# Shifted due times by kind of job, engine-wise patience, and the query/key split as four jobs, in a transformer block whose order of work is planned at build time

### What is the reference?

```python
# x: (16, 1024, 256); 16 heads of 16; one modulation (sa, ca, ga, sb, cb, gb) for each of the 16 samples
ga = (2 * (ga >= 0) - 1) * jnp.maximum(jnp.abs(ga), 0.25)        # gb the same
h = _layernorm(x) * (1 + ca) + sa
x = x + ga * attention(h)       # q, k, v, o projections; scores/4 + ALiBi slopes*(k-q), causal, softmax
h = _layernorm(x) * (1 + cb) + sb
x = x + gb * ffn(h)

def ffn(x):                     # I = 704
    gate = fp4_linear(x, w_gate)
    y = fp4_linear(x, w_up)
    return fp4_linear(jax.nn.silu(gate) * y, w_down)

def fp4_linear(x, w):           # both quantised to the E2M1 grid in blocks of 16, scale = max|x|/6
    return fp4_quant_dequant(x) @ fp4_quant_dequant(w).T
```

### Which lines change?

Four things are changed in the plan, and with them the order of jobs on every engine. Each job's due time gets an offset by engine and kind (`SHIFT`, in us). The span of starts that counts as "now" is set by engine (`PATIENCE`, in place of 0.05 us for all). The kinds `N2` and `LR` (the reciprocal square roots on VectorE) join those that the model keeps apart from GpSimd's work. The split of a q or k part is four jobs in place of one, so that other GpSimd jobs may be placed between its steps. The instructions are the same ones; only their order, the PSUM banks they use, and so the counts they wait for, can differ.

```diff
-    APART = ("LN", "XR", "XQ", "HR", "HQ", "N3", "SM", "WQ", "QROW")
+    APART = ("LN", "XR", "XQ", "HR", "HQ", "N2", "N3", "LR", "SM", "WQ", "QROW")
+
+    SHIFT = {"ACT CO": 2.0, "ACT GA": -16.0, "ACT T": -2.0, "ACT U": -7.0, "DVE DN": -4.0, "DVE HQ": 11.0, "DVE LN": 11.0,
+             "DVE N2": 4.0, "DVE N3": 10.0, "DVE S": -7.0, "DVE XR": -32.0, "PE DN": 1.0, "PE GA": 16.0, "PE O": 11.0,
+             "PE T": -5.0, "PE TR": -1.0, "PE U": 6.0, "PE XT": -15.0, "POOL FOLD": 4.0, "POOL HIGH": 3.0,
+             "POOL MID": -11.0, "POOL MUL": 1.0, "POOL RES": 15.0, "POOL REST": -2.0, "POOL WG": 3.0, "POOL XQ": 9.0,
+             "SP FROW": 4.0, "SP MOVE": 5.0, "SP OUT": -8.0, "SP RBC": 12.0, "SP TOP": -11.0, "SP XIN": 17.0}
+
+    PATIENCE = {"ACT": 0.3, "DVE": 0.05, "PE": 0.05, "POOL": 0.3, "SP": 0.8}
...
+        due += self.SHIFT.get(engine + " " + event[0], 0.0)
         self.jobs[engine, event] = (cost, due, [a for a in after if a], lag, ring, takes, lock, banks)
...
-                rank = (max(t, start + 0.05), due)
+                rank = (max(t, start + self.PATIENCE.get(key[0], 0.0)), due)
...
-            p.add("POOL", ("SPL", b, u), 6.5, due, ("ACT", ("U", b, u, 0)), ("ACT", ("U", b, u, 1)),
+            p.add("POOL", ("HIGH", b, u), 1.1, due, ("ACT", ("U", b, u, 0)), ("ACT", ("U", b, u, 1)),
                   ("POOL", ("SPL", b, u - 1)) if u else ("POOL", ("SPL", b - 1, 3)), *free)
+            p.add("POOL", ("REST", b, u), 2.2, due, ("POOL", ("HIGH", b, u)))
+            p.add("POOL", ("MID", b, u), 1.1, due, ("POOL", ("REST", b, u)))
+            p.add("POOL", ("SPL", b, u), 2.2, due, ("POOL", ("MID", b, u)))
...
-                    if kind == "SPL":
-                        split(b, e[2])
+                    if kind in ("HIGH", "REST", "MID", "SPL"):
+                        u = e[2]
+                        dst, src, done = parts[PART_SLOT[u]], qk[u % 2], b * 4 + u + 1
+                        if kind == "HIGH":
...
+                            nc.gpsimd.tensor_scalar(dst[:, 0, :], src, 1.0, 1.0, ALU.mult, ALU.mult).then_inc(high_done, 1)
+                        elif kind == "REST":
+                            pool.wait_ge(high_done, done)
+                            nc.gpsimd.tensor_tensor(src, src, dst[:, 0, :], ALU.subtract).then_inc(rest_done, 1)
+                        elif kind == "MID":
+                            pool.wait_ge(rest_done, done)
+                            nc.gpsimd.tensor_scalar(dst[:, 1, :], src, 1.0, 1.0, ALU.mult, ALU.mult).then_inc(mid_done, 1)
+                        else:
+                            pool.wait_ge(mid_done, done)
+                            nc.gpsimd.tensor_tensor(dst[:, 2, :], src, dst[:, 1, :], ALU.subtract).then_inc(split_done, 1)
```

More of the change, by code:

```diff
@@ L957, in _ @@
             nc.gpsimd.memset(wdT[:, FC - 1, :], 0.0).then_inc(pad_clear, 1)
[L959 to L976, removed]
             def run():
@@ L980, in run @@
                     kind, b = e[0], e[1]
-                    if kind == "SPL":
-                        split(b, e[2])
+                    if kind in ("HIGH", "REST", "MID", "SPL"):
+                        u = e[2]
+                        dst, src, done = parts[PART_SLOT[u]], qk[u % 2], b * 4 + u + 1
+                        if kind == "HIGH":
+                            if u == 3:
+                                for g in (0, 1):
+                                    pool.wait_ge(part_in[0, g], b * 96 + 96)
+                            elif b:
+                                old = (3, 1, 2)[u]
+                                for g in (2 * (old // 2), 2 * (old // 2) + 1):
+                                    pool.wait_ge(part_in[old, g], b * 96)
+                            pool.wait_ge(a_free, max(in_a["U", b, u, hf] for hf in range(2)))
+                            nc.gpsimd.tensor_scalar(dst[:, 0, :], src, 1.0, 1.0, ALU.mult, ALU.mult).then_inc(high_done, 1)
[8 more added lines that the diff above has]
+                            nc.gpsimd.tensor_tensor(dst[:, 2, :], src, dst[:, 1, :], ALU.subtract).then_inc(split_done, 1)
                     elif kind == "OB":
```

### What does the profiler show before the change?

One profiled execution on the slowest core, in us unless ns is written; L12 is line 12 of the kernel. 1 busy time (PEld: TensorE's weight loads), 2 busy tenths in 40 slices (PEclk: granted clock), 3 DMA queues, 4 the chain that ended last, 5 costly groups with the idle time before them and its releaser, 6 DMA issues.

```text
span 3881.4 us, 57828 instructions
## 1 busy us (share of the span) xinstructions
PE 3570.4 (92%) x21300; PEld 1882.3 (48%) x21300; DVE 3109.8 (80%) x6061; ACT 1902.2 (49%) x3471; POOL 1285.0 (33%) x918
## 2 busy tenths in 40 slices
PE   5999999999999999999999999999999999999967
PEld 2334454544555554455544555455455545444435
DVE  9888779788887878879787887878878787877745
ACT  2455545455554545545445444554545454554521
POOL 5214234142332414324242332514334242332223
PEclk7899999999999999999999999999999999999988
DMA  7251323332342331333332242332333233232000
GB/s 125 35 95 34 67 48 53 61 48 49 55 66 49 59 57 35 65 55 52 57 55 48 49 70 48 56 60 38 60 56 58 49 61 52 39 61 39 20 25 11
DMA packets 158188, 205.51 MB, mean 53 GB/s; under 512 B 44036, under 2 KB 98004, under 8 KB 157908
## 3 DMA queue, kind: packets, MB, share of 16 engines
q1 hardware_dynamic: 157908, 201.82, 30.7%
HBM read 63.78 MB, written 17.89 MB: 21 GB/s over the span
## 4 chain that ended last, share of the span: by engine, by line
PE 68%; DVE 15%; ACT 9%; issue 3%; DMA 3%; SPq 3%; POOL 0%; POOLq 0%; ACTq 0%; DVEq 0%
PE banks L690 12%; PE banks L713 10%; PE banks L673 10%; PE banks L800 7%; PE banks L823 7%; PE banks L807 7%; ACT arena L874 6%; DVE banks L1103 3%; PE banks L738 3%; PE banks L781 3%; PE banks L769 3%; SPq L561 2%; DMA sums<-oT 2%; PE banks L816 2%; PE banks L676 2%
## 5 line engine op out<-in xcount | busy, mean ns | idle before, releaser
L874 ACT ACTIVATE arena<-banks 128x512 f32<-128x512 f32 (+1 forms) x2432 | 1274.4, 582 | 1008.1 <-PE banks L676 597.0
L1103 DVE CUSTOM_DVE_ANT_0 banks<-banks,mask 128x640 f32<-128x640 f32 (+3 forms) x1024 | 1033.3, 1043 | 123.7 <-PE banks L713 115.1
L673 PE MATMUL banks<-qa,ka 105*128 105x512 bf16 (+3 forms) x3072 | 817.0, 329 | 119.9 <-ACT arena L874 100.2
L713 PE MATMUL banks<-ka,qa 102*128 102x512 bf16 (+3 forms) x3072 | 753.0, 331 | 38.6 <-DVE top L1103 18.6
L690 PE MATMUL banks<-arena,va 128*17 128x512 f32 (+3 forms) x6144 | 643.7, 493 | 18.8 <-ACT arena L874 15.2
L673 PEld LDWEIGHTS banks<-qa,ka 105*128 105x128 bf16 x3072 | 279.7, 97 | 684.4 <-ACT arena L874 436.0
L1008 POOL TENSOR_TENSOR hid<-hid,tm 128x704 f32<-128x704 f32 x128 | 214.6, 1677 | 727.5 <-DVE hid L1077 727.5
L1101 DVE TENSOR_REDUCE top<-banks 128x2 f32<-128x768 f32 (+3 forms) x384 | 387.6, 1040 | 79.8 <-PE banks L718 75.8
L713 PEld LDWEIGHTS banks<-ka,qa 102*128 102x128 bf16 x3072 | 260.0, 99 | 379.0 <-DVE top L1103 106.6
L823 PE MATMUL banks<-wdT,hqT 128*128 128x256 f32 x1536 | 368.4, 391 | 2.8 <-ACT hqT L917 2.8
L1022 POOL TENSOR_TENSOR xr<-xr,delta 128x256 f32<-128x256 f32 x128 | 103.7, 810 | 675.7 <-DVE delta L1219 675.7
(11 more groups left out here) (146 smaller groups left out, 4703.8 us busy)
## 6 DMA issues: line engine op xcount, KB each, us to landing
qa<-parts SPq DMA_DIRECT2D x384, 128.0 KB, 4.5
ka<-parts SPq DMA_DIRECT2D x384, 128.0 KB, 5.2
xa<-in_x SPq DMA_DIRECT2D x16, 1024.0 KB, 9.9
rsumT<-rsum_dram SPq DMA_DIRECT2D x64, 256.0 KB
onT<-oT SPq DMA_DIRECT2D x256, 64.0 KB, 4.3
xr<-in_x SPq DMA_DIRECT2D x64, 256.0 KB, 2.7
out_x<-xr SPq DMA_DIRECT2D x64, 256.0 KB, 2.2
ffn_rows<-rows_dram SPq DMA_DIRECT2D x16, 384.0 KB, 7.3
```

The costliest lines, as they stand in the source:

```text
L673: mm = pe.matmul(ps[:, m * w:(m + 1) * w], ka[g][0:KT, h, kt * P:(kt + 1) * P], qa[g][0:KT, h, q0:q0 + w], start=heads < G, stop=heads == ...
L713: mm = pe.matmul(ps[:, at:at + z - a], qa[g][0:KS, h0 + m, qt * P:(qt + 1) * P], ka[g][0:KS, h0 + m, a:z], start=qt > 0, stop=qt == 0 or h ...
L874: nc.scalar.activation(probs[:, s % P_SLOTS, j * heads:(j + 1) * heads, 0:w], ps[:, 0:heads * w].rearrange("p (h q) -> p h q", h=heads), A ...
L1103: nc.vector.tensor_tensor_reduce(out=ps, in0=ps, in1=mask[:, S - w:S], scale=1.0, scalar=MASKED, op0=ALU.add, op1=ALU.max, accum_out=tops) ...
```

### What were the times without the change?

| What | Value |
|---|---|
| time, median of 3 | 3885.8 us (3885.79 to 3888.7) |
| profiled execution's own time | 3883.77 us |
| its span | 3881.4 us |
| PE (matmuls) busy | 3570.4 us, 92% |
| DVE (VectorE) busy | 3109.8 us, 80% |
| ACT (ScalarE) busy | 1902.2 us, 49% |
| POOL (GpSimd) busy | 1285.0 us, 33% |
| chain that ended last | PE 68%, DVE 15%, ACT 9%, issue 3%, DMA 3%, SyncE's queue 3% |

### Faster or slower?

The kernel now needs 1.6% less time.

The changed kernel takes 3824.2 us (median of 4, 3820.9 to 3828.0) against 3885.8 us: ratio 0.9838, 95% interval 0.9826 to 0.9851, so 1.6% faster. The profiled execution took 3827.99 us; its span is 55.2 us shorter than that of before.

A forecast was written before the change was run, and what follows sets the result against it. PE was taken to bound the kernel, so only its idle time could shrink. From 3885.8 us, 20 us for the steady part and 5 us for the ends were subtracted: about 3861 us, range 3810 to 3905 us.

The forecast's parts named there:

- the ends: Fixed head and last feed-forward part, outside 400 to 3600 us: fewer jobs compete there, so a gain of 5 us.
- The steady part: From 400 to 3600 us: the shifts gain a fifth of PE's 105 us of waits for ScalarE and VectorE, about 20 us.
- The split is off the path, GpSimd is a third busy: GpSimd's split: ScalarE waited for it only 7.6 us in two waits, so it was held to be off the path.
- The rival: On PE: gate matmuls held back, exponentials forward bunch scores; waits for ScalarE add 44 us, about 3930 us; slower: 0.25.
- The four-job split: On GpSimd: making the split four jobs gives at most a few us.

### Why was the prediction right in direction and too small?

The prediction was 3861 us, 25 us less than before, with a range of 3810 to 3905 us. Measured were 3824.2 us, 61.6 us less. The direction and the range were right, the size was not.

**The main cause.** The shifted due times carry the change. With the shifts alone the kernel took 3831.0 us; with everything but the shifts it took 3954.8 us, 67 us more than before. The new order takes away most of PE's waits for ScalarE's exponentials in the steady batches, 2 to 13 (103 us before, 5.6 us after), and shortens both ends. Of the 55.2 us by which the profiled span fell, 15.1 us are from twelve steady batches, 15.6 us from setup and the first two batches, 24.5 us from the last two and the last feed-forward part (the tail).

**The term that was mis-sized: the ends, 5 us forecast, some 30 to 40 us measured.** The prediction held that a fixed head and a last feed-forward part, where fewer jobs compete, leave little to gain. With all outside batches 2 to 13 counted as ends they gave 40.1 us. With the prediction's own bounds, 400 and 3600 us, carried over to the kernel after by the count of transposed scores, they gave about 32 us. From the last attention matmul to the end PE was busy 95.55 us of 160.1, so the time there is that of a chain with waits in it. With the gate matmuls of the last batch alone due 16 us later (and the first batch's transposed scores 5 us earlier) the tail was 149.7 us in place of 160.1; with the whole change it is 148.1. PE there makes a tile's up-projection ahead of the next tile's gate, and its waits ahead of the transposes, one in each of four pairs of tiles, fall from 25.0 to 15.6 us. At the start, the same run showed that the earlier transposed scores alone give nothing (4.7 us won in the first attention period, 7.1 us lost in the second); the shifts together give 15.3 us there, and which of them does it is open. The other three parts lengthen the setup, from 111.7 to 128.3 us.

**The steady part, 20 us forecast, 15 us measured (23 us by the prediction's bounds): right in size, but by luck, as two larger effects cancel.** The prediction took a fifth of 105 us of waits. In truth the waits for the exponentials nearly vanished, and waits for VectorE came up: 113 us in batches 2 to 13, up to 3.9 us at a time, where before they were 27 us. With GpSimd's split cut to 8 of 1024 columns (part of the computation left out) and the orders untouched, the kernel after took 3664.1 us, 160 us less, and a steady batch 218.4 us in place of 230.4. The same cut gave the kernel before 12.6 us. So the new order could give PE much more than it does. In batches 2 to 13 the thin split took 94 us from PE's idle time (134 to 40) and 49 us from its busy time (2631 to 2582).

**"The split is off the path, GpSimd is a third busy": this step failed.** In PE's waits of these batches GpSimd is not named, so the list of waits does not show it. It shows in the length of VectorE's instructions. The rows of VectorE in batches 2 to 13 (line, instruction, count, busy us, mean ns, idle before), before:

```profile
L1103 DVE CUSTOM_DVE_ANT_0 banks<-banks,mask 128x1024 f32<-128x1024 f32 x192 | 232.8, 1243 | 28.0 <-PE banks L713 26.6
L1191 DVE SCALAR_TENSOR_TENSOR xb<-xb,rs,ffn_rows 128x256 f32<-128x256 f32 x96 | 42.3, 482 | 1.7
L1076 DVE TENSOR_SCALAR tm<-tm 128x512 f32<-128x512 f32 x48 | 20.5, 427 | 1.7
```

and after:

```profile
L1116 DVE CUSTOM_DVE_ANT_0 banks<-banks,mask 128x1024 f32<-128x1024 f32 x192 | 231.9, 1254 | 45.4 <-PE banks L725 45.4
L1204 DVE SCALAR_TENSOR_TENSOR xb<-xb,rs,ffn_rows 128x256 f32<-128x256 f32 x96 | 92.5, 1003 | 1.7
L1089 DVE TENSOR_SCALAR tm<-tm 128x512 f32<-128x512 f32 x48 | 63.7, 1327 | 1.7
```

These two instructions, which read SBUF alone, grew from 482 to 1003 ns and from 427 to 1327 ns; the maxima, which read one of their operands from PSUM, stayed at 1243 and 1254 ns. Not every instruction on SBUF grew: the multiplication that scales the hidden part (`hid`, 128x704) was stretched before (1134 ns, 912 with the split cut there) and takes 886 ns after. The new order moved the clashes and added to them: the thin split took 77 us from VectorE's busy time in the kernel before, 175 us in the kernel after. The Trainium skill's page "SBUF — State Buffer", section "SBUF: two separate sides", says that VectorE and GpSimd share one pair of SBUF ports as an exclusive lock: a GpSimd instruction, and a VectorE instruction in a two-port mode or with two SBUF inputs (the latter only against a GpSimd instruction that reads SBUF), hold it for the whole instruction, and the other waits. The trace agrees for the normalisation, whose instructions have two SBUF inputs: two pairs of them took 3.27 and 4.71 us and ended 0.26 and 0.27 us after a GpSimd instruction that reads SBUF, where a pair beside an idle GpSimd took 0.88 us. In which mode the second instruction, with one SBUF input, ran, the trace does not show.

That it is GpSimd's activity and not a wait for the split's results was tested. With the results released early on 8 columns, and GpSimd then busy for at least as long on spare buffers, the kernel took 3778.4 us, so 114 of the 160 us came back. The other 46 us stay unexplained. The long wait for the maxima's banks did not return in that run (17.4 us, against 64.1 with the change and 18.8 with the split cut), so for this wait the cause is read from the timeline and from the cut split alone.

Nor is GpSimd the only thing that can hold the steady batches at 230 us. With the shifts alone they took 230.6 us each while VectorE was busy 2228 us, 127 us less than with the whole change: there VectorE's reciprocal waited for a DMA ahead of the maxima, and PE waited 61.2 us for these. The other three parts put one hold-up in place of another.

**Part of the give-back is the clock.** A wait of 3.9 us was followed, 1.0 us later, by 3.4 us at a granted 0.50, and a wait of 2.56 us by 3.4 us at 0.50. The steady batches have 92.2 us at that level with the change, as many with the shifts alone, 3.4 us before, and none with the split cut. As an estimate, 92.2 us of busy time at half rate would be 46 us at the full one; measured, PE's busy time is 49 us less with the split cut.

**The rival, that bunched scores make PE wait oftener for ScalarE and the time comes to 3930 us, did not come about:** these waits all but went. Without the shifts the kernel did take 3954.8 us, near the rival's time, but not by its mechanism: the transposed scores' waits for the exponentials were 68.1 us in batches 2 to 13, against 75.7 us before.

**The four-job split, forecast at a few us:** its own worth cannot be told here, as no run has it alone. Added to the shifts, the three other parts bring 3831.0 to 3824.2 us, within the overlap of the two intervals; without the shifts they cost 67 us. What they do hangs on the order around them.

### What carries over to other kernels?

When a change reorders work, size the head and the tail from their own idle time, by the chain that bounds them; here setup, the first two and last two batches and the tail were 28% of the span (1101.6 of 3881.4 us) and gave 40 of 55 us. Before an engine is called off the path for its low busy share, compare the mean times of the same instructions on the engine that works beside it: a growth of busy time with an equal count can be a wait that no list of waits names. And look at the longest waits as well as at their sum: here PE's idle time in the steady batches fell from 148 to 134 us, but its waits grew longer, and the time at half clock rose from 3.4 to 92.2 us.

### What did the runs show of the hardware?

- Between VectorE and GpSimd the cost of running together was large: with the split cut to 8 columns a steady batch fell from 230.4 to 218.4 us, with VectorE's busy time in batches 2 to 13 down from 2355.0 to 2180.0 us. With GpSimd's work put back on buffers that nobody else reads, VectorE was busy 2335.5 us and 114 of the 160 us came back. In a kernel where TensorE is 93% busy I had not expected this much to hang on it.
- One idle stretch of 3.9 us of TensorE in dense work was followed, 1.0 us later, by 3.4 us at 1.2 GHz, and one of 2.56 us by as much. In the kernel before, the only such stretch of the steady batches came after a wait of 1.77 us.
